# A graph kernel of four layers: GpSimd makes the layers' selections in place of an idle write

### What is the reference?

```python
def rgcn_conv(x, edge_index, edge_type, W, root, bias):
    src, dst = edge_index
    out = x @ root + bias
    for r in range(8):
        mask = edge_type == r
        h = x @ W[r]
        msg = where(mask[:, None], h[src], 0)
        agg = segment_sum(msg, dst, N)
        cnt = segment_sum(mask, dst, N)
        out = out + agg / maximum(cnt, 1.0)[:, None]
    return out

h = maximum(layernorm(x), 0)
for W, root, b in three layers:
    h = relu(rgcn_conv(h, edge_index, edge_type_8, W, root, b))
x = x + h
h = maximum(layernorm(x), 0)
g = h + segment_sum(h[src], dst, N)
g = relu(g @ W1 + b1) @ W2 + b2
g = (g - mean(g, 0)) * rsqrt(var(g, 0) + 1e-5) * gamma + beta
out = x + g
```

### What does the change do?

GpSimd makes the selections of the layers: eight before its first gather of a layer tile, and then one ahead of each gather, for the tile eight further on. The write behind each gather of a layer tile is gone; `PAUSE` is used by nothing now. VectorE makes no layer selection. TensorE waits for selections by fours instead of eights. 40 tiles instead of 48 are taken from the untransformed rows, and behind each of their gathers 320 words are written instead of 224. The number of gathers stays.

```diff
--- before.py
+++ after.py
@@ -33,7 +33,10 @@
 SLOTS = 24
 BATCH = 8
 FREE = 2
-PAUSE = 224
+PAUSE = 264
+HEAD_PAUSE = 320
+SEL_STEP = 4
+SEL_LEAD = 8
 AHEAD_OF_PE = 12
 SELS = 32
 CHUNK = 16
@@ -59,7 +62,7 @@
 FILLS = 4
 REGS = 16
 
-FORE = 48
+FORE = 40
 FORE_RING = 12
 FORE_PACE = 2
 FORE_SPAN = 48
@@ -262,7 +265,7 @@
         count = sb("count", [P, 2, BATCH])
         col_i = sb("col_i", [P, 1], I32)
         rest = sb("rest", [P, 4 * P])
-        slow = sb("slow", [P, 2, PAUSE])
+        slow = sb("slow", [P, 2, HEAD_PAUSE])
 
 
 
@@ -547,8 +550,8 @@
 
         def sum_tile(pe, L, t):
             G = TILES * L + t
-            if G % BATCH == 0:
-                pe.wait_ge(s_sel, (G - FORE) // BATCH + 1)
+            if G % SEL_STEP == 0:
+                pe.wait_ge(s_sel, (G - FORE) // SEL_STEP + 1)
             if G in END_TILES:
                 pe.wait_ge(s_end, 16 * ENDS * (L + 1))
                 mine, edges = end_rows, slice(0, ENDS)
@@ -948,22 +951,17 @@
             dve.wait_ge(s_match, g + 1)
             nc.vector.reciprocal(norm[:, BATCH * g:BATCH * g + BATCH], count[:, g % 2, :]).then_inc(s_norm, 1)
 
-        def select(dve, L, t):
-
-            G = TILES * L + t
-            if t % BATCH == 0:
-                if G >= FORE + SELS:
-                    dve.wait_ge(s_mm, (G - FORE - SELS + BATCH) // FREE)
-                if L == 0:
-                    dve.wait_ge(s_norm, t // BATCH + 1)
-            mine, dst = sel[:, G % SELS, :], dst_f[:, t:t + 1]
+        def select(pool, G):
+
+            L, t = G // TILES, G % TILES
+            if L == 0 and (t == FORE or t % BATCH == 0):
+                pool.wait_ge(s_norm, t // BATCH + 1)
+            if G == TILES:
+                pool.wait_ge(s_late_made, 1)
+            weight = late_norm[:, t:t + 1] if L and t < LATE_TILES else norm[:, t:t + 1]
             here = iota[:, EARLY + start_of[t]:EARLY + start_of[t] + SPAN]
-            if L < GIN:
-                weight = late_norm[:, t:t + 1] if L and t < LATE_TILES else norm[:, t:t + 1]
-                done = nc.vector.tensor_scalar(mine, here, dst, weight, ALU.is_equal, ALU.mult)
-            else:
-                done = nc.vector.tensor_scalar(mine, here, dst, None, ALU.is_equal)
-            if t % BATCH == BATCH - 1:
+            done = nc.gpsimd.tensor_scalar(sel[:, G % SELS, :], here, dst_f[:, t:t + 1], weight, ALU.is_equal, ALU.mult)
+            if G % SEL_STEP == SEL_STEP - 1:
                 done.then_inc(s_sel, 1)
 
         def close_residual(dve, k):
@@ -1226,11 +1224,11 @@
             pool.wait_ge(s_src, 32)
             pool.wait_ge(s_x0, 16 * GROUPS)
 
-            def rest_a_while(G):
+            def rest_a_while(G, words):
 
                 if G % 2 == 0 and G:
                     pool.wait_ge(s_rested, G // 2)
-                done = nc.gpsimd.memset(slow[:, G % 2, :], 0.0)
+                done = nc.gpsimd.memset(slow[:, G % 2, 0:words], 0.0)
                 if G % 2 == 1:
                     done.then_inc(s_rested, 1)
 
@@ -1238,7 +1236,7 @@
                 pool.indirect_dma_start(fore_rows[:, t, :], None, x0_table,
                                         bass.IndirectOffsetOnAxis(ap=src_i[:, t:t + 1], axis=0)
                                         ).then_inc(s_fore_row[t // BATCH], 16)
-                rest_a_while(t)
+                rest_a_while(t, HEAD_PAUSE)
             pool.wait_ge(s_idx, 1)
             pool.wait_ge(s_flag, 1)
             fast = pool.value_load(flag[0:1, 0:1], min_val=0, max_val=1)
@@ -1249,6 +1247,9 @@
                                         bass.IndirectOffsetOnAxis(ap=column, axis=0)).then_inc(landed, 16)
 
             with pool.If(fast != 0):
+                pool.wait_ge(s_iota, 1)
+                for G in range(FORE, FORE + SEL_LEAD):
+                    select(pool, G)
                 for L in range(GIN):
                     if L == 0:
                         wait_table(pool, L)
@@ -1262,8 +1263,9 @@
                             wait_table(pool, L)
                         if G % FREE == 0 and G >= FORE + AHEAD_OF_PE:
                             pool.wait_ge(s_mm, (G + FREE - AHEAD_OF_PE - FORE) // FREE)
+                        if G + SEL_LEAD < GIN * TILES:
+                            select(pool, G + SEL_LEAD)
                         if G in END_TILES:
-                            rest_a_while(G)
                             continue
                         if L and t < LATE_TILES:
                             pool.indirect_dma_start(rows[:, G % SLOTS, :], None, h_tables[L][0:REL * NOT_LATE, :],
@@ -1489,9 +1490,7 @@
                     match_to(t + BATCH + 1)
                 match_to(FORE + BATCH)
                 for t in range(FORE, HEAD + SELS - BATCH, BATCH):
-                    for s in range(t, t + BATCH):
-                        select(dve, 0, s)
-                        match_to(s + BATCH + 1)
+                    match_to(t + 2 * BATCH)
                     for f in range(FORE_RING + FORE_PACE * (t - FORE), min(FORE_RING + FORE_PACE * (t - FORE + BATCH), FORE)):
                         fore_select(dve, f)
                     done_to = t + BATCH
@@ -1518,8 +1516,6 @@
                 late_turns = [b for b in range(BLOCKS) if turn_of(1, b, 1) >= TILES]
                 nodes = []
                 for s in range(TILES + AHEAD):
-                    if s < TILES:
-                        select(dve, 1, s)
                     if 0 <= s - LO_BEHIND < TILES:
                         lows(dve, s - LO_BEHIND)
                     if s >= ADD_BEHIND:
@@ -1545,7 +1541,6 @@
                              (t + (7.5 if few else 16), k, split_rest, (k,)), (t + (9 if few else 19), k, part2, (k,))]
                 todo.sort(key=lambda item: item[:2])
                 for s in range(TILES):
-                    select(dve, L, s)
                     while todo and todo[0][0] <= s:
                         when, n, work, given = todo.pop(0)
                         work(dve, *given)
```

### What does the profiler show before the change?

How to read it: one execution, slowest core, us unless ns; L and a number is a source line. 1 busy time by engine, 2 the same in 40 slices (tenths; PEclk the granted TensorE clock), 3 DMA queues, 4 the chain that set the end, 5 groups by cost and what they waited for, 6 DMA issues and landing times.

```text
span 1835.8 us, 18738 instructions
## 1 busy us (share of the span) xinstructions
PE 1279.8 (70%) x4604; PEld 847.9 (46%) x4627; DVE 866.6 (47%) x3270; ACT 652.0 (36%) x1147; POOL 1568.7 (85%) x2502
## 2 busy tenths in 40 slices
PE   7798665747476877676766768785666666667777
PEld 3375443435354554343434435464444444444554
DVE  5775754454543366666666666652222212122213
ACT  6404100000000377777777777732012011112123
POOL 5888888888888888888888888888888888888881
PEclk9997665555555655656575756565567675757688
DMA  7822332323232311212121212131111111111111
GB/s 245 310 65 91 96 116 71 117 71 106 85 97 63 104 48 47 92 46 94 47 93 48 88 51 81 59 104 46 46 46 48 46 47 46 46 46 47 47 46 48
DMA packets 70011, 144.26 MB, mean 79 GB/s; under 512 B 23487, under 2 KB 37048, under 8 KB 69896
## 3 DMA queue, kind: packets, MB, share of 16 engines
q0 software_dynamic: 39840, 81.67, 15.7%
q1 hardware_dynamic: 29624, 60.67, 9.2%
q10 hardware_dynamic: 432, 0.64, 0.1%
HBM read 100.23 MB, written 42.67 MB: 78 GB/s over the span
## 4 chain that ended last, share of the span: by engine, by line
POOL 74%; issue 10%; PE 9%; DMA 4%; DVE 1%; ACT 1%; POOLq 0%; SPq 0%; DVEq 0%
POOL rows L1248 54%; POOL slow L1233 18%; DMA rows<-h_table,idx 3%; POOL early L1238 2%; PE ps_agg L561 2%; PE ps_h L530 2%; PE ps_a L579 2%; PE ps_agg L616 1%; PE ps_agg L590 1%; PE ps_agg L539 0%; ACT early L732 0%; PE ps_a L648 0%; DMA x_rows<-in_x 0%; DVE sel L963 0%; DVE early L1059 0%
## 5 line engine op out<-in xcount | busy, mean ns | idle before, releaser
L1248 POOL DMA_INDIRECT rows<-h_table,idx x1175 | 1121.1, 954 | 201.3 <-issue 188.5
L561 PE MATMUL ps_agg<-sel,rows 128*128 128x64 f32 (+14 forms) x2764 | 745.9, 386 | 517.9 <-DMA rows<-h_table,idx 509.9
L561 PEld LDWEIGHTS ps_agg<-sel,rows 128*128 128x128 f32 x2764 | 628.1, 288 | 839.8 <-DMA rows<-h_table,idx 641.6
L963 DVE TENSOR_SCALAR sel<-iota,early,norm 128x64 f32<-128x64 f32 x1178 | 376.3, 365 | 466.2 <-PE ps_agg L561 464.8
L1233 POOL MEMSET slow<- 128x224 f32 x1248 | 379.2, 304 | 0.7
L1059 DVE TENSOR_TENSOR early<-ps_a,early 128x300 f32 x416 | 197.8, 476 | 200.5 <-PE ps_a L648 196.1
L845 ACT ACTIVATE scratch<-scratch,ones 128x300 bf16<-128x300 f32 x416 | 223.5, 537 | 85.8 <-PE ps_a L648 84.2
L851 ACT ACTIVATE scratch<-iota,code_lo 128x300 f32<-128x300 f32 x416 | 226.4, 545 | 12.5
L530 PE MATMUL ps_h<-w_all,xT 128*128 128x512 f32 x300 | 209.9, 817 | 2.0 <-ACT stage L752 1.8
L941 DVE TENSOR_SCALAR_CACHE_REDUCE agg_s<-scratch,key_f 128x256 bf16<-128x256 int16 x416 | 192.3, 471 | 6.6 <-DMA scratch<-key_rows 5.1
L648 PE MATMUL ps_a<-scratch 128*128 128x300 bf16 x416 | 174.6, 421 | 2.8 <-DVE early L1059 2.2
(11 more groups left out here) (158 smaller groups left out, 761.2 us busy)
## 6 DMA issues: line engine op xcount, KB each, us to landing
h_table<-stage SPq DMA_DIRECT2D x65, 512.0 KB, 3.0
rows<-h_table,idx POOLq DMA_INDIRECT x1175, 2.5
scratch<-key_rows SPq DMA_DIRECT2D x26, 544.0 KB, 4.3
h_table<-scratch SPq DMA_DIRECT2D x10, 512.0 KB, 6.4
x_rows<-in_x SPq DMA_DIRECT2D x6, 256.0 KB, 6.3
w_all<-in_W SPq DMA_DIRECT2D x3, 512.0 KB, 7.6
x_table<-early SPq DMA_DIRECT2D x6, 256.0 KB, 2.3
out<-early SPq DMA_DIRECT2D x6, 256.0 KB
```

What stands on the lines that cost most here:

```text
L561: mm = nc.tensor.matmul(sums_of(L, k)[:, at:at + width], mine, sel[edges, G % SELS, in_window:in_window + width], start=False, stop=(t == ...
L963: done = nc.vector.tensor_scalar(mine, here, dst, weight, ALU.is_equal, ALU.mult)
L1248: pool.indirect_dma_start(rows[:, slot, :], None, table, bass.IndirectOffsetOnAxis(ap=column, axis=0)).then_inc(landed, 16)
```

### How fast was the old version?

| | before |
|---|---|
| time, median of 3 | 1839.38 us |
| profiled execution | 1837.92 us, span 1835.8 us |
| granted TensorE clock, mean | 0.638 |
| GpSimd busy | 1568.7 us (85%), 2502 instructions |
| TensorE matmul busy | 1279.8 us (70%) |
| VectorE busy | 866.6 us (47%) |
| ScalarE busy | 652.0 us (36%) |

### What happened to the run time?

Run time went up by 27.1%.

The changed kernel takes 2337.38 us (median of 8 runs, 2334.94 to 2340.77) against 1839.12 us before: 1.2709 times as long, 95% interval 1.2695 to 1.2723. The forecast was 1808 us, between 1750 and 1885.

A forecast was written before the change was run, and what follows sets the result against it. GpSimd was taken to bound the kernel from first gather to last. 1839 us less 29 (shorter cycles), less about 8 (fewer meetings with VectorE, fewer waits), plus 6 (head) gave about 1808, 8 times in 10 between 1750 and 1885.

The forecast's parts named there:

- GpSimd bounds the kernel, and nothing hides what is added to its cycle: First gather to last: GpSimd holds 74% of the chain that ended last; its cycle is 1.41 us for some 1,245 tiles.
- A selection of 64 columns takes 280 ns on GpSimd, between 230 and 360: Layer cycles on GpSimd: a 280 ns selection replaces the 304 ns write; 1.41 to 1.39 us, 29 us back over 1,208 cycles.
- The gather keeps its time: GpSimd's cycle: the gather was taken as 0.95 us, with no change to its time in the sum.
- The write's 304 ns leave the stream: GpSimd's layer cycles: about 1,200 idle writes of 304 ns go, and as many selections of 128x64 enter.
- VectorE's 376 us of selections buy nothing by themselves: VectorE, 47% busy: taking 376.3 us of selections from it gives nothing by itself.
- The 4 us guessed for GpSimd meeting VectorE less often: GpSimd's stream: a guessed gain of another 4 us because it meets VectorE less often.
- The head costs about 6 us: Ahead of the first layer: 40 writes of 320 words cost 3.5 us more, eight selections made ahead about 2 us.
- The way to slower, a selection of 360 ns and about 1900 us: GpSimd's layer cycles: at 360 ns a selection each grows by 56 ns, 68 us over 1,208; slower had chance 0.33.

### Why was the prediction wrong?

The main cause of the measured outcome: GpSimd's stream sets the time of the layers, tile by tile, and the selection costs it 600 ns where the idle write cost 304. That is 361 of the 498.6 us by which the span grew; the gathers, at 1030 ns for 954, are 92 us, and longer gaps 43 us. One edit shows it: with such a selection in place of each write in the kernel before, read by nobody, and the real selections still made by VectorE, the kernel took 2353.69 us.

- **GpSimd bounds the kernel, and nothing hides what is added to its cycle: right.** It holds 83% of the chain that ended last after the change, 74% before. Splitting each selection in two, 0.35 us more a tile, cost 425 us over 1,208 tiles; a constant weight, 70 ns less a tile, gave 86 us back.
- **A selection of 64 columns takes 280 ns on GpSimd, between 230 and 360: wrong, and this is the step that failed.** It measured 600 ns. The price was read off two affine selections of 384 and 512 columns, as 178 ns and 0.83 ns a column. That line was nearly right for its own operation, 254 ns measured at 64 columns for 231, and with such a selection in place of the write the kernel took 1798.69 us. For `tensor_scalar` with two operands read per partition it doesn't hold: 32 columns took 484 ns and 64 took 600, so by a straight line about 370 ns an instruction and 3.6 ns a column. Reading the weight per partition is 70 ns of it; with a constant the instruction still took 530 ns. How the rest divides between the other per-partition operand, the two operations and the instruction itself no run separates. The range was set around a number that no row had, and was far too narrow for that. The Trainium skill (GPSIMD Engine Reference, Engine selection) advises VectorE rather than GpSimd for elementwise work on a tile. This case agrees: 365 ns on VectorE for the same selection, 600 on GpSimd. The same section of the Trainium skill calls work with one input on GpSimd roughly line-rate. Here the instruction with one tensor input took 3.6 ns more for each further column, by the line through its two sizes, where the affine selection's two long rows give 0.83. So the two operations differ by a factor of four on the same engine, and the measurement decides.
- **The gather keeps its time: wrong.** The sum put nothing on the gather without giving a reason. It rose from 0.95 to 1.03 us, and 0.04 us of gap appeared behind it: 92 and 43 us over the run. The cause is a selection of this kind in the cycle, whether or not it stands right ahead of the gather. With a write between selection and gather it stayed at 1.03 us; without any filler, or with an affine selection, it was 0.95; and in the changed kernel itself the last gathers, with no selection ahead of them any more, take 0.95 again. Why the one operation does this and the other doesn't stays open.
- **The write's 304 ns leave the stream: right for an exchange, not for the write alone.** Behind the selection the gap ahead of the gather stayed at 0.17 us, so in the exchange all of the 304 ns count. With the write left out and nothing in its place the kernel took 1648.13 us: 191 us less, not the 365 of 1,200 times 304 ns, as the gap grew from 0.17 to 0.30 us. A filler therefore hides about 0.13 us of gap, and a cycle with no filler at all is 1.25 us. Against that one the selection costs 0.58 us a tile.
- **VectorE's 376 us of selections buy nothing by themselves: right, or nearly.** Its busy time fell by 209 us and the kernel became slower. The 4 us guessed for GpSimd meeting VectorE less often were too few: with VectorE's selections kept, GpSimd's took 612 ns on average instead of 600, some 14 us over the run.
- **The head costs about 6 us: right in kind, a little small.** 40 wide tiles with 320 words behind each cost 3.3 us, near the 3.5 forecast. The nine selections in a row took 5.13 us, about 570 ns each, not the 280 assumed; the eight made ahead are 4.6 us for 2. The 41st gather began at 88.28 us for 79.86 before. No run shows what eight fewer wide tiles gave back.
- **The way to slower, a selection of 360 ns and about 1900 us: it named the right term, and sized it too small.** It also left the gather out. The same sum with what was measured, 0.30 + 0.08 + 0.04 us over 1,208 cycles, is 507 us over 1839, or 2346 us against 2337 measured.

TensorE's clock isn't behind it. The mean granted clock fell from 0.638 to 0.590, but TensorE waited 894 us for rows instead of 510, and GpSimd waited 0.3 us for TensorE: TensorE had time to spare.

### What carries over to other kernels?

Before work is moved to an engine that sets the pace, price it by a row of that very instruction on that engine at that size; a neighbour's row (here the affine selection, 254 ns for 600) can be off by more than two. An idle filler isn't free room: what replaces it has to be shorter than it. And a filler's own time isn't what leaving it out gives back (0.165 us of the write's 0.30). Nor need the neighbours keep their time: the gather went from 954 to 1030 ns. VectorE, busy 47% of the time and 1% of the chain that ended last, had nothing that needed relief.

### What did the runs show of the hardware?

- GpSimd's `tensor_scalar` with two per-partition operands, float32, 128 partitions: 484 ns at 32 columns, 600 at 64, 530 at 64 with one of the operands a constant. Its affine selection takes 254 ns at 64 columns.
- An indirect gather of 128 rows took 0.95 us alone, beside a memset or beside an affine selection, and 1.03 us when a `tensor_scalar` of 64 columns, or two of 32, ran in the same cycle, even with a memset between the two.
- The gap ahead of a gather is 0.17 us behind a filler and 0.30 us straight behind another gather; so a memset of 0.30 us cost the stream only 0.165 us.
- The idle write of the kernel before cost 10% of its time: without it behind the layers' gathers the kernel took 1648.13 us for 1839.
